# Copying the later heads' query stacks before the loads of the fourth pair's keys on the SP queue

## The chip, the cores and the metric

The kernel runs on all eight cores of one Trainium2 chip. Two cores share a batch: each takes every second query of it, and all weights. The metric is the device time of one launch in microseconds, set by the slowest of the eight cores.

## What is computed

A gated cross-attention with 16 heads and a gated feed-forward layer with a 2:4 sparsity step. Batch 4, 512 queries, 1601 keys, width 512.

```python
def _mha(q, k, v):
    ...
    scores = jnp.einsum('bhqd,bhkd->bhqk', qh, kh) / math.sqrt(hd)
    qi = jnp.arange(Sq)[:, None] + (Sk - Sq)
    ki = jnp.arange(Sk)[None, :]
    causal = ki <= qi
    scores = jnp.where(causal[None, None], scores, jnp.asarray(MASKED_BIAS, scores.dtype))
    attn = jax.nn.softmax(scores, axis=-1)
    out = jnp.einsum('bhqk,bhkd->bhqd', attn, vh)
...
x = x + jnp.tanh(g_xattn[0]) * _L0_xattn_ref(_layernorm(x, axis=-1), ctx_2048, ctx_2048)
x = x + jnp.tanh(g_ffn[0]) * _L0_ffn_ref(_layernorm(x, axis=-1), L0_ffn_w_gate, L0_ffn_w_up, L0_ffn_w_down)
```

The feed-forward layer is silu(x w_gate) times (x w_up); of each four neighbours the two of largest magnitude are kept, and the result is multiplied by w_down.

## The kernel before

**Precision.** Operands in 32-bit float are split into a rounded part (hi) and the rest (lo), and a product is made from three terms. For attention the three terms are stacked in the contraction: `k_stack` holds a head's keys as 96 partitions (hi, hi, lo, each 32 wide) and a row of ones, `q_stack` the queries as (hi, lo, hi) and a row with the negated maximum. So one matmul makes the whole product.

**Heads.** The 16 heads are 8 pairs, `u` from 0 to 7. The two heads of pair 0 are done one after the other ("alone", 7 steps each, lines L668 to L673 on ScalarE, L1079 and L1102 on TensorE). From `u = 1` the two heads of a pair are done together over 13 key tiles in 7 steps (ScalarE L727, TensorE L1119 and L1140). Beside the scores and values of pair `u`, TensorE makes the score chunks from which VectorE reads the maximum of pair `u + 1` (L1045 into `ps_max`, VectorE L811 and L808). In period `u = 1` the first of them is chunk 0 of pair 2.

**Keys.** The first four pairs (0 to 3) have their keys sent already three times over, in `k3`; the profile calls the tensor k and its buffer k_raw. `load_first(r)` loads the two heads of pair `r` in two DMAs of 600.8 KB into one half of the two-slot buffer `k3_raw`, so pairs 2 and 3 wait until the parts of pairs 0 and 1 have been taken out of it. ScalarE rounds a part (`round_first`, L610, into `k_stack`), GpSimd subtracts (`split_first`, L390) and raises `k3_lo_ready`. Pair 3's eight parts stand on ScalarE behind the exponentials of key tiles 1 to 8 of period `u = 1`: the order there is the exponentials of tiles 0 and 1, `copy_o_alone(1)` (L635), the first part of pair 3, the exponential of tile 2, the second part, and so on.

**Queries.** The queries of pairs 0 and 1 are turned into the stack directly. Those of pairs 2 to 7 are turned as whole groups of 128 columns (`turn_groups`), rounded into `qT_hi` and `qT_lo` (L604, and VectorE `rest_groups`, L798, which raises `qg_lo_ready` twice), and then `fill_queries` copies them to their partitions of `q_stack` by 12 DMAs from on-chip memory to on-chip memory of 96 KB each. `q_loaded[0]` counts the first six (`j` 0 and 1: pairs 2, 4 and 6), `q_loaded[1]` the last six (pairs 3, 5 and 7). TensorE waits for all of `q_loaded[0]` ahead of chunk 0 of pair 2, and for all of `q_loaded[1]` ahead of chunk 0 of pair 3:

```python
if u in (2, 3) and i == 0:

    pe.wait_ge(q_loaded[u % 2], 16 * STACK_DMAS)
    pe.wait_ge(ones_copied, 16)
```

**What sets the order.** Every engine's list is written out by hand, and an engine takes its list strictly in order. All loads of the attention are issued by the SP queue, so a wait in its list holds up every load behind it. Behind the part that is changed stand the keys of groups 2 and 3 (`load_k`, which wait for pair 2's parts) and the first two weight pieces.

Of the kernel before, what the change touches and what calls it, by code (L numbers as in the profile page):

```python
# [45 lines left out]
def build(nc, SK, x, k3, kT, v, consts, g_xattn, g_ffn, w_gate, w_up, w_down, out):  # L46
    SQ, D = x.shape
    JB, _, PIECE = w_gate.shape
    M = PIECE // D
    QT = SQ // P  # L50
# [90 lines left out]
    with ExitStack() as es, ExitStack() as attention, ExitStack() as ffn:  # L141
# [84 lines left out]
        def w_raw(q):  # L226

            i = q % W_SLOTS
            if i < FIRST_SLOTS:
                return w_early_raw[:, i, :]  # L230
            return w_mid_raw[:, i - FIRST_SLOTS, :] if i < EARLY_SLOTS else w_late_raw[:, i - EARLY_SLOTS, :]
# [90 lines left out]
        def wait_slot(eng, q):  # L322

            if q >= W_SLOTS:
                kind, j = ORDER[q - W_SLOTS]
                eng.wait_ge(*((gate_ready, 2 * j + 2), (up_ready, 2 * j + 2), (kept_used, j + 1))[kind])
            elif q == EARLY_SLOTS:
                eng.wait_ge(s_ready, exp_of(PAIRS - 1, KT - 1) + 1)
# [10 lines left out]
        def exp_of(u, kt):  # L339

            return ALONE * len(STEPS) + KT * (u - 1) + kt
# [12 lines left out]
        def wait_middle(eng):  # L354

            for r in range(2):
                wait_stack(eng, G - 1, r)
                eng.wait_ge(q_loaded[r], 16 * STACK_DMAS)
# [7 lines left out]
        def later(g):  # L366

            return g - FIRST // 2
# [11 lines left out]
        def parts_until(r, hh, key):  # L380

            return 1 + max(i for i, p in enumerate(FIRST_PARTS) if p[:2] == (r, hh) and p[2] < key)
# [26 lines left out]
        @block.sync  # L409
        def _(sp):  # L410
            def load_first(r):

                if r >= 2:

                    sp.wait_ge(k3_lo_ready, parts_until(r - 2, 1, SK))
                for hh in range(2):
                    sp.dma_start(k3_raw[:, r % 2, hh, :], k3[r, :, hh, :]).then_inc(k3_loaded[r % 2][hh], 16)

            def load_k(g):

                sp.wait_ge(k3_lo_ready, parts_until(2, 1, SK))
                sp.dma_start(kT_raw[:, later(g), :], kT_v[g]).then_inc(k_loaded[later(g)], 16)

            def load_v(g):
                if g >= 2:

                    sp.wait_ge(pv_done, exp_of(2 * g - 3, KT - 1) + 1)
                sp.dma_start(v_ones[:, g % 2, :, :, :], v[g]).then_inc(v_loaded[g % 2], 16)

            def fill_stack(g):  # L430

                sp.wait_ge(k_hi_ready, 2 * later(g) + 2)
                sp.wait_ge(k_lo_ready, 2 * later(g) + 2)
                for j in range(HG):

                    sp.wait_ge(s_ready, exp_of(2 * (g - 2) + j // 2, KT - 1) + 1)
                    for n, part in enumerate((kT_hi, kT_hi, kT_lo)):
                        sp.dma_start(k_stack[HD * n:HD * n + HD, HG * (g % 2) + j, :].bitcast(F32),
                                     part[HD * j:HD * j + HD, :].bitcast(F32)).then_inc(stack_loaded[g % 2][j // 2], 16)

            def fill_queries():

                sp.wait_ge(qg_lo_ready, len(QG_BANKS))
                for j in range(HG):
                    for n, part in enumerate((qT_hi, qT_lo, qT_hi)):
                        to = q_stack[HD * n:HD * n + HD, HG:, :].rearrange("p (g j) q -> p j g q", j=HG)[:, j]
                        sp.dma_start(to.bitcast(F32), part[HD * j:HD * j + HD, :, :].bitcast(F32)
                                     ).then_inc(q_loaded[j // 2], 16)

            def load_w(q):  # L450
                kind, j = ORDER[q]
                wait_slot(sp, q)
                sp.dma_start(w_raw(q), (w_gate, w_up, w_down)[kind][j]).then_inc(w_loaded[q % W_SLOTS], 16)

            sp.dma_start(x_sb[:, 0, :], x_v[:, 0, :]).then_inc(x_loaded[0], 16)
            load_first(0)
            load_first(1)
            load_v(0)
            load_v(1)

            sp.wait_ge(ones_set, 1)
            sp.dma_start(k_stack[3 * HD:3 * HD + 1, HG:, :].bitcast(F32), k_stack[3 * HD:3 * HD + 1, 0:HG, :].bitcast(F32)
                         ).then_inc(ones_copied, 16)
            load_first(2)
            load_first(3)
            fill_queries()
            for g in range(FIRST // 2, G):
                load_k(g)
            for q in range(FIRST_SLOTS // 2):
                load_w(q)  # L470
            for g in range(FIRST // 2, G):
                fill_stack(g)
                load_v(g)
                if g == FIRST // 2:
                    for q in range(FIRST_SLOTS // 2, FIRST_SLOTS):
                        load_w(q)
            wait_middle(sp)
            for q in range(FIRST_SLOTS, PIECES):
                load_w(q)
            for i, (_bank, t, a, b, _first) in enumerate(DOWN_LAST):  # L480

                sp.wait_ge(y_ready, i + 1)
                sp.dma_start(out_v[t, :, a:b], x_sb[:, t, a:b]).then_inc(y_stored, 16)
            sp.wait_ge(y_stored, 16 * len(DOWN_LAST))
# [894 lines left out]
```

## Time and profile before

| | us |
|---|---|
| median of 2 runs | 211.97 (210.01 to 213.93) |
| profiled execution | 212.92 |
| span of its slowest core (core 3) | 211.1 |
| spans of cores 0, 1, 2, 4, 5, 6 | 206.1 to 206.8 |
| spans of cores 3 and 7 | 211.1 and 210.4 |

The span is the time between a core's first and last instruction; the profiled execution's own time is 1.82 us above the span of its slowest core. The profile is of core 3. Matmul times are modelled at their ends, and a busy TensorE is not TensorE at its peak.

### The profile page before, as it was taken

How to read it: one execution, taken by the hardware profiler on the slowest of the kernel's cores; microseconds unless marked ns; L12 is line 12 of the kernel's file. 1: busy time of each engine (PE TensorE's matmuls, PEld its weight loads, DVE VectorE, ACT ScalarE, POOL GpSimd, SP SyncE). 2: the span in 40 equal slices, each digit the busy share in tenths (PEclk: the TensorE clock that was granted, in tenths of full speed). 3: DMA queues.
4: the chain of work that ended last, by engine and by line, in shares of the span. 5: the costliest groups of instructions: out<-in, count | busy, mean ns of one | idle time of the engine just before them, and what ended most of it. 6: DMA issues, size and time to landing. Idle time of an engine off the chain costs nothing.

```text
span 211.1 us, 3840 instructions; the slowest of 8 cores (206.1 to 211.1 us)
## 1 busy us (share of the span) xinstructions
PE 203.7 (96%) x1420; PEld 144.2 (68%) x1420; DVE 126.2 (60%) x333; ACT 130.5 (62%) x263; POOL 79.8 (38%) x66
## 2 busy tenths in 40 slices
PE   5999999799999999999999999999999999999994
PEld 1455555447665656666666665469999999988884
DVE  2667876446666775777657702483694296386722
ACT  2189877755886785876758678247666916963200
POOL 8199876465665069260632517100101000110000
PEclk9999999859999999999999999999999999999999
DMA  5999929899059799969200000540499999199002
GB/s 134 238 230 358 222 73 245 194 283 352 31 115 220 169 399 267 235 177 376 116 3 0 0 3 0 206 192 3 98 273 244 264 301 217 20 192 185 5 0 99
DMA packets 7898, 35.58 MB, mean 169 GB/s; under 512 B 1468, under 2 KB 2876, under 8 KB 5704
## 3 DMA queue, kind: packets, MB, share of 16 engines
q1 hardware_dynamic: 6584, 29.58, 47.4%
q0 software_dynamic: 720, 5.24, 12.5%
q10 hardware_dynamic: 576, 0.53, 1.0%
q8 instruction: 11, 0.18, 0.3%
q14 instruction: 7, 0.06, 0.1%
HBM read 28.69 MB, written 0.52 MB: 138 GB/s over the span
## 4 chain that ended last, share of the span: by engine, by line
PE 85%; DMA 4%; POOL 3%; DVE 3%; issue 2%; ACT 1%; SPq 0%; ACTq 0%; POOLq 0%
PE ps_o L1140 19%; PE ps_max L1045 14%; PE ps_max L1269 11%; PE ps_s L1269 11%; PE ps_o L1286 10%; PE ps_s L1119 9%; DMA k_raw<-k 4%; PE ps_o L1102 3%; POOL k_stack L390 3%; PE ps_s L1079 1%; PE ps_m L1054 1%; PE ps_max L1119 1%; PE ps_s L1129 1%; DVE xn L562 1%; PE ps_m L1286 1%
## 5 line engine op out<-in xcount | busy, mean ns | idle before, releaser
L811 DVE TENSOR_REDUCE max_part<-ps_max 128x1 f32<-128x512 f32 (+1 forms) x80 | 49.3, 647 | 21.8 <-PE ps_max L1045 21.3
L727 ACT ACTIVATE probs<-ps_s 128x512 f32<-128x512 f32 (+4 forms) x85 | 41.7, 531 | 23.0 <-PE ps_s L1119 12.6
L1045 PE MATMUL ps_max<-k_stack,q_stack 96*128 96x512 f32 (+2 forms) x112 | 45.6, 430 | 1.2 <-POOL k_stack L390 1.2
L1140 PE MATMUL ps_o<-probs,v_ones 128*33 128x256 f32 (+4 forms) x364 | 44.5, 364 | 0.0
L390 POOL TENSOR_TENSOR k_stack<-k_raw,k_stack 32x512 fp32r<-32x512 f32 (+4 forms) x25 | 31.4, 1273 | 15.3 <-ACT k_stack L610 15.0
L1045 PEld LDWEIGHTS ps_max<-k_stack,q_stack 96*128 96x128 f32 x112 | 20.6, 193 | 18.3 <-issue 8.8
L1140 PEld LDWEIGHTS ps_o<-probs,v_ones 128*33 128x33 f32 (+1 forms) x364 | 17.4, 112 | 17.1 <-issue 4.7
L1119 PE MATMUL ps_s<-q_stack,k_stack 97*128 97x256 f32 (+4 forms) x170 | 27.2, 278 | 0.2
L494 POOL TENSOR_TENSOR w_early_lo<-w_early_raw,w_early_hi 128x512 fp32r<-128x512 f32 x16 | 20.3, 1278 | 18.3 <-ACT w_early_hi L682 18.3
L1119 PEld LDWEIGHTS ps_s<-q_stack,k_stack 97*128 97x128 f32 (+1 forms) x170 | 24.4, 188 | 3.2 <-ACT probs L727 1.5
L682 ACT ACTIVATE w_early_hi<-w_early_raw 128x512 fp32r<-128x512 f32 x32 | 20.1, 627 | 0.3 <-DMA w_early_raw<-w_down 0.3
L808 DVE CUSTOM_DVE_ANT_0 hidden_out<-ps_max,consts_sb 128x322 f32<-128x322 f32 (+1 forms) x32 | 14.5, 455 | 8.9 <-PE ps_max L1045 8.8
L610 ACT ACTIVATE k_stack<-k_raw 96x512 fp32r<-96x512 f32 (+4 forms) x25 | 15.3, 623 | 5.2 <-DMA k_raw<-k 5.2
L1167 PE MATMUL ps_o<-warm 128*128 128x512 bf16 x53 | 16.0, 433 | 2.3 <-DVE ps_o L783 2.3
L531 POOL DMA_DIRECT2D w_early_lo<-w_down x4 | 3.4, 861 | 33.6 <-ACT w_early_lo L685 33.6
L494 POOL TENSOR_TENSOR w_mid_lo<-w_mid_raw,w_mid_hi 128x512 fp32r<-128x512 f32 x8 | 10.2, 1277 | 14.0 <-ACT w_mid_hi L682 14.0
L1167 PEld LDWEIGHTS ps_o<-warm 128*128 128x128 bf16 x53 | 5.6, 108 | 10.2 <-issue 4.5
L1286 PE MATMUL ps_o<-w_early_lo,kept_hi 128*128 128x512 f32 (+1 forms) x32 | 12.0, 376 | 0.0
L1286 PE MATMUL ps_o<-w_early_hi,kept_hi 128*128 128x512 f32 (+1 forms) x32 | 12.0, 376 | 0.0
L1286 PE MATMUL ps_o<-w_early_hi,kept_lo 128*128 128x512 f32 (+1 forms) x32 | 12.0, 376 | 0.0
L501 POOL TENSOR_TENSOR kT_lo<-kT_raw,kT_hi 128x1024 fp32r<-128x1024 f32 (+1 forms) x4 | 7.1, 1778 | 9.3 <-ACT kT_hi L590 9.3
L962 DVE SCALAR_TENSOR_TENSOR silu<-silu,ps_max 128x512 f32<-128x512 f32 x8 | 5.5, 685 | 8.5 <-ACT silu L762 8.5
(165 smaller groups left out, 400.0 us busy)
## 6 DMA issues: line engine op xcount, KB each, us to landing
k_raw<-k SPq DMA_DIRECT2D x8, 600.8 KB, 9.3
w_early_raw<-w_down SPq DMA_DIRECT2D x4, 1024.0 KB, 11.9
w_early_lo<-w_down POOLq DMA_DIRECT2D x4, 1024.0 KB, 10.5
v_ones<-v SPq DMA_DIRECT2D x4, 858.0 KB, 11.7
k_stack<-kT_hi SPq DMA_DIRECT2D x16, 200.2 KB, 4.4
w_early_raw<-w_gate SPq DMA_DIRECT2D x2, 1024.0 KB, 10.6
w_early_raw<-w_up SPq DMA_DIRECT2D x2, 1024.0 KB, 13.7
kT_raw<-kT SPq DMA_DIRECT2D x2, 801.0 KB, 8.4
```

The source lines that it names most:

```text
L390: eng.tensor_tensor(lo, k3_raw[2 * HD:3 * HD, r % 2, hh, a:b], lo.bitcast(F32), ALU.subtract).then_inc(k3_lo_ready, 1)
L494: pool.tensor_tensor(lo[:, s], w_raw(q)[:, s], hi[:, s].bitcast(F32), ALU.subtract).then_inc(w_lo_pool, 1)
L610: act.activation(k_stack[0:3 * HD, 2 * r + hh, a:b], k3_raw[:, r % 2, hh, a:b], ACT.Copy).then_inc(k3_hi_ready, 1)
L682: act.activation(hi[:, s], w_raw(q)[:, s], ACT.Copy).then_inc(w_hi_ready, 1)
L727: act.activation(probs[0:K, e % P_RING, :, q0:SQ], score_bank(u, kt)[0:K, :].rearrange("p (h q) -> p h q", h=2)[:, :, q0:SQ], ACT.Exp, sca ...
L811: dve.tensor_reduce(part, bank[:, 0:w], AX.X, ALU.max).then_inc(max_read, 1)
L1045: pe.matmul(bank[:, 0:w], q_stack[0:3 * HD, 2 * u + hh, P * t:P * t + P], k_stack[0:3 * HD, slot(2 * u + hh), a:a + w], start=True, stop=T ...
L1119: last = pe.matmul(bank[0:K, SQ * hh + q0:SQ * hh + SQ], k_stack[:, slot(h), P * kt:P * kt + K], q_stack[:, h, q0:], start=hh == 0, stop=h ...
L1140: last = pe.matmul(unit_bank(u)[64 * hh:64 * hh + VW, q0:SQ], v_ones[0:K, g % 2, kt, 2 * (u % 2) + hh, 0:VW], probs[0:K, e % P_RING, hh, q ...
L1167: pe.matmul(bank[:, :], warm[:, 0:P], warm[:, :], start=True, stop=True)
L1269: last = pe.matmul(bank[n % 2][:, SQ * mm:SQ * mm + SQ], w[:, c, 2 * d + mm, :], xx[:, c, :], start=mm == 0 and c == 0 and k == 0, stop=mm ...
L1286: last = pe.matmul(bank[:, 0:b - a], x[:, j, m, P * t:P * t + P], w[:, m, a:b], start=j == first and m == 0 and k == 0, stop=j == JB - 1 a ...
```

## The change

In the program of the SP queue, the call that copies the query stacks now stands between the loads of pair 2's and pair 3's keys. Nothing else differs; the other four engines have the same list as before.

```diff
@@ -462,8 +462,8 @@
             sp.dma_start(k_stack[3 * HD:3 * HD + 1, HG:, :].bitcast(F32), k_stack[3 * HD:3 * HD + 1, 0:HG, :].bitcast(F32)
                          ).then_inc(ones_copied, 16)
             load_first(2)
+            fill_queries()
             load_first(3)
-            fill_queries()
             for g in range(FIRST // 2, G):
                 load_k(g)
             for q in range(FIRST_SLOTS // 2):
```

The SP queue's list at this place, before. The first two rows are pair 2's keys, the next two pair 3's; the waits in brackets are those ahead of a row.

```order
L462 DMA k_stack<-k_stack 1x12x534 [waits ones_set]
L417 DMA k_raw<-k 96x1602 [waits k3_lo_ready]
L417 DMA k_raw<-k 96x1602
L417 DMA k_raw<-k 96x1602 [waits k3_lo_ready]
L417 DMA k_raw<-k 96x1602
L447 DMA q_stack<-qT_hi 32x3x256 [waits qg_lo_ready]
L447 DMA q_stack<-qT_lo 32x3x256
```

The same place after the change, and the difference around it. The minus and plus rows are the two loads of pair 3's keys with their wait.

```order
 L462 DMA k_stack<-k_stack 1x12x534 [waits ones_set]
-L417 DMA k_raw<-k 96x1602 [waits k3_lo_ready]
-L417 DMA k_raw<-k 96x1602
 L417 DMA k_raw<-k 96x1602 [waits k3_lo_ready]
 L417 DMA k_raw<-k 96x1602
...
 L447 DMA q_stack<-qT_lo 32x3x256
 L447 DMA q_stack<-qT_hi 32x3x256
+L417 DMA k_raw<-k 96x1602 [waits k3_lo_ready]
+L417 DMA k_raw<-k 96x1602
 L422 DMA kT_raw<-kT 128x1602 [waits k3_lo_ready] x2
```

The 12 copies have moved ahead of pair 3's two loads and of the wait for pair 1's parts; their own wait (`qg_lo_ready`) has moved ahead of those two loads.

## Rows read from the trace of the kernel before

**Rows 1.** Spans and mean granted TensorE clock of each core.

```profile
core 2: 206.1 us, clock 1.000
core 3: 211.1 us, clock 0.984
...
core 5: 206.7 us, clock 1.000
...
core 7: 210.4 us, clock 0.992
```

**Rows 2.** Busy time by stage, core 3: length, PE, PEld, DVE, ACT, POOL, PEclk, DMA, GB/s.

```profile
40.00:42.50 2.50, 2.50 (x12) 1.42 (x13) 2.48 (x6) 2.15 (x5) 1.17 (x1) 0.72 0.45 146
42.50:45.00 2.50, 2.50 (x12) 1.44 (x9) 0.80 (x2) 0.59 (x2) 2.15 (x3) 0.50 1.02 315
...
47.50:50.00 2.50, 2.50 (x19) 2.02 (x17) 0.69 (x1) 1.36 (x3) 0.95 (x2) 0.92 0.95 297
```

**Rows 3.** Timeline of core 3, PE: start, length, line, operation, idle before.

```profile
39.43 0.69 PE L1045 MATMUL ps_max<-k_stack,q_stack 96*128 96x512 f32 x2 [1.15 <-POOL k_stack L390]
```

**Rows 4.** The parts of `k_stack` and the SP queue on core 3.

```profile
30.92 1.66 POOL L390 TENSOR_TENSOR k_stack<-k_raw,k_stack 32x322 fp32r<-32x322 f32 x2
...
28.22 0.74 SPq L447 DMA_DIRECT2D q_stack<-qT_hi  x1
29.00 1.81 SPq L447 DMA_DIRECT2D q_stack<-qT_lo  x1
...
33.09 1.22 SPq L447 DMA_DIRECT2D q_stack<-qT_hi  x2
...
36.88 0.59 SPq L447 DMA_DIRECT2D q_stack<-qT_hi  x1
```

**Rows 5.** The query copy issued at 33.09 on core 3: us to landing, min/median/max.

```profile
DMA to landing us min/median/max: 6.3/6.3/6.3
```

**Rows 6.** Core 5: landing of the copy issued at 31.35, and its PE.

```profile
DMA to landing us min/median/max: 6.5/6.5/6.5
...
37.23 0.74 PE L1119 MATMUL ps_s<-q_stack,k_stack 97*128 97x256 f32 x4
37.91 0.70 PE L1045 MATMUL ps_max<-k_stack,q_stack 96*128 96x512 f32 x2
```

**Rows 7.** When the later heads' queries are ready: core 3, then core 5.

```profile
23.69 0.41 DVE L798 TENSOR_TENSOR qT_lo<-ps_m,qT_hi 128x256 fp32r<-128x256 f32 x1
23.36 0.41 DVE L798 TENSOR_TENSOR qT_lo<-ps_m,qT_hi 128x256 fp32r<-128x256 f32 x1
```

**Rows 8.** First, sixth (with seventh) and last query copy on core 5's SP queue.

```profile
27.90 0.74 SPq L447 DMA_DIRECT2D q_stack<-qT_hi  x1
...
31.35 1.22 SPq L447 DMA_DIRECT2D q_stack<-qT_hi  x2
...
35.15 0.59 SPq L447 DMA_DIRECT2D q_stack<-qT_hi  x1
```

**Rows 9.** Core 3's DMA engines from 24.1 to 37.5 us in 40 slices, busy tenths.

```profile
DMA  9999794300000000065698968978999869999999
```

**Rows 10.** Landing of the first load of pair 3: core 3, then core 5.

```profile
DMA to landing us min/median/max: 6.7/6.7/6.7
...
DMA to landing us min/median/max: 5.3/5.3/5.3
```

**Rows 11.** Timeline of ACT around pair 3's first part: core 3, then core 5.

```profile
40.63 0.62 ACT L610 ACTIVATE k_stack<-k_raw 96x512 fp32r<-96x512 f32 x1
...
39.11 0.62 ACT L610 ACTIVATE k_stack<-k_raw 96x512 fp32r<-96x512 f32 x1
40.63 0.58 ACT L727 ACTIVATE probs<-ps_s 128x512 f32<-128x512 f32 x1
```

**Rows 12.** Core 5's PE at the scores of tiles 4 and 5; core 7's PE at the wait.

```profile
41.52 0.64 PE L1119 MATMUL ps_s<-q_stack,k_stack 97*128 97x256 f32 x4
...
40.00 0.70 PE L1045 MATMUL ps_max<-k_stack,q_stack 96*128 96x512 f32 x2 [1.22 <-POOL k_stack L390]
```

## The prediction

> **What bounds the kernel now.** The table of cores comes first. Six cores end at 206.1 to 206.8 us with a granted TensorE clock of 1.000; core 3 needs 211.1 and core 7 needs 210.4, with 0.984 and 0.992 [rows 1]. The metric is the slowest core's, so the question is what cores 3 and 7 do that the others don't. The page's list of engines shows TensorE busy nearly all the time on every core, so a core's end moves only with TensorE's idle time and its clock.
>
> The table by stage answers for core 3. From 40.0 us on the granted clock reads 0.72, 0.50, 0.50 and 0.92 in four stretches of 2.5 us (the third is as the second) [rows 2], and 1.00 elsewhere; 0.50 is the lower of its two levels, 1.2 in place of 2.4 GHz. The clock so lost is 2.5 x (0.28 + 0.50 + 0.50 + 0.08) = 3.4 us. The timeline names the place: the first two chunks of pair 2 begin at 39.43, after 1.15 us without work, so the scores of pair 1's first tiles ended at 38.28 [rows 3].
>
> The profile puts this wait down to a part that GpSimd makes at L390. That doesn't fit: the chunks need only pair 2's first head, and the last two of its four parts end at 32.58 [rows 4]. The other thing TensorE waits for here is the six query copies of `q_loaded[0]`. The order of the copies is hi, lo, hi for each of four steps, so the sixth is the first of the two issued from 33.09 on; it lands 6.3 us after its issue, at 39.4 [rows 4, 5]. The chunk starts at 39.43. So **the query copies, not the keys, end the wait**. Core 7 has the same gap: 1.22 us without work, until 40.00 [rows 12]. On core 5 the sixth copy is issued at 31.35 and lands 6.5 us later, at about 37.9, as TensorE ends its scores at 37.97; it goes on without a gap [rows 6, 8]. The good cores pass by some 0.1 us.
>
> **What the change removes.** The copies' data are ready when VectorE's second L798 ends: 23.69 + 0.41 = 24.10 on core 3, 23.77 on core 5 [rows 7]. Before, SP stood then in the wait for pair 1's parts and began the copies at 28.22 and 27.90 [rows 4, 8]. Now it waits only for L798, so the copies begin 4.1 us earlier on both. The sixth is then issued at 33.09 - 4.1 = 29.0 on core 3 and, with the same 6.3 us, lands at 35.3, 3 us ahead of the need at 38.28. The 1.15 us go. Pair 2's keys still stand ahead of the copies, so nothing that TensorE needs before 38.28 is late. The copies also find free transfer engines: core 3's are empty from about 26.8 to 29.8 (the slices with 0, 0.335 us each) [rows 9], a hole that pair 3's loads can't fill as they are issued only just ahead of the copies. What is next late at this place is nothing that I can find: scores, keys and the `ps_max` banks are all ready.
>
> With the gap gone, I expect the clock to stay at 1.00 as it does on the six cores that pass the same place without one. The lower clock begins right behind the gap on both cores that have it and on no other [rows 1, 2, 12]. The Trainium skill, "TensorE: Matmul & The Clock Gate", Part 1, says that activity holds the throttle released and its absence brings it back; the rows above agree, with 0.50 after the gap.
>
> **What the change adds.** Pair 3's two loads go behind 12 copies. Issuing the 12 takes 27.90 to 35.74 = 7.84 us on core 5 [rows 8], and 28.22 to 37.47 = 9.25 us on core 3, which has one issue of 1.81 among them [rows 4]. So pair 3's loads, which stood just ahead of the first copy, are now issued at 23.77 + 7.84 = 31.6 on core 5 and at 24.10 + 9.25 = 33.4 on core 3: some 4 to 5 us later. The wait for pair 1's parts is long over. The first load took 6.7 us to land on core 3 and 5.3 on core 5 [rows 10]. That makes 40.1 and 36.9 us, with core 5's time for core 3 38.7.
>
> Who needs it: ScalarE's first part of pair 3. On core 5 it starts at 39.11 [rows 11], so 2.2 us are to spare (0.8 with 6.7 us). On core 3 it stood at 40.63 [rows 11], behind `copy_o_alone`, which needs values that TensorE makes behind the gap; without the 1.15 us it stands at about 39.5. So there the key is between 0.8 us early and 0.6 us late. Being late by up to 0.6 costs nothing: on core 5 the exponential of tile 3 ends at 40.63 + 0.58 = 41.21, and the scores of tile 5, the first to wait for it, are the second half of the group that begins at 41.52, about 41.8 [rows 11, 12]. That is a cover of 0.6 us. If it is used up, ScalarE's list holds back the exponentials and TensorE waits. Pair 3's second head is needed only some 4 us after the first. The loads of `load_k` and the first weight pieces keep their waits and their place, and stand well ahead of the part of the list that reads them (periods 1 and 3 on ScalarE); they cost nothing. I take 0 for the whole addition, with 0.6 us of wait on the worst core as its other end.
>
> A page would make this addition smaller. By the Trainium skill, "DMA: Bandwidth & Descriptors", Anatomy of one DMA, a transfer takes about 2.0 us plus its bytes over 436 GB/s; estimated from that page, 3.4 us for a load of 600.8 KB, and pair 3's first head would land at 36.8 on core 3. The rows have 5.3 to 6.7, as two loads and copies run at once, and the sum goes by them.
>
> **The sum.** Core 3: 211.1 - 1.15 - 3.4 = 206.6 us, or from the other side, core 5's 206.7 plus the 0.31 us by which core 3 ends those scores later (38.28 against 37.97) = 207.0. Core 7 ends them at 40.00 - 1.22 = 38.78, 0.81 us behind core 5 [rows 3, 6, 12]; this lag is there ahead of the change and stays: 206.7 + 0.81 = 207.5. Core 2 shows that such a shift carries to the end, early there and 206.1. So the slowest core needs about 207.5 us. With the profiled execution's 1.82 us around the span: **209.3 us**, 3.6 below that execution's 212.92 and 1.3% below the median of 211.97. The two runs before lie 3.9 us apart, about as much as this loss; the faster one, 210.01, may be one in which no core lost its clock. So the sum stays near the lower end of what this kernel already does: the gain is that it does so in each run.
>
> **The rivals.**
> *The clock is lost all the same.* If cores 3 and 7 lose the 3.4 or so for another reason, only the gap of 1.15 us goes: 212.92 - 1.15 = 211.8; with a short wait for late keys (1 us on ScalarE, less the cover of 0.6) on a late core, it would be the same. For it: two cores only, and what a short gap does to the clock is read from these two alone. Against it: both, and no other, had the gap just ahead. Range 210.5 to 212.
> *The keys come late* (slower than before). The copies are now issued behind pair 2's loads while the transfer engines are full until 26.8 [rows 9]. If a full queue makes issues long, as the one of 1.81 us did, and 12 copies take 1.0 us each on average, they end at 36.1; the first key lands 6.7 later, at 42.8, 3.3 behind its need at 39.5. Less the cover, TensorE waits 2.7 us, and loses 3.4 by the clock: 207.0 + 2.7 + 3.4 + 1.82 = 214.9 on a core like 3, 215.4 to 217 on one as late as core 7 or with the second load as slow. It decides from about 0.75 to 0.8 us for a copy up: there the landing passes the cover. Against it: before, the copies followed right behind two loads and still took 7.84 / 12 = 0.65 to 9.25 / 12 = 0.77.
> *More than forecast.* If the start is as early as core 2's on all cores and the lag of core 7 was of that one execution: 206.1 to 206.8 + 1.82 = 207.9 to 208.6, and a baseline nearer to the slower of its two runs would call this over 2%.
> *Nothing changes*, as the copies were no wait at all: the landing at 39.4 speaks against it; in with the first rival.
>
> **How the numbers follow.** Forecast (208.3 to 210.3) 0.62; more than forecast 0.13; clock lost all the same, or no change 0.18; keys late 0.07. Without the last and the outer edge of the others, the range is 207.8 to 211.8. Two per cent of 211.97 is 4.2 us, about what a measurement of this kernel can tell from no change: faster by over 2% is below 207.7, slower above 216.2. The forecast lies within; with the spread of the baseline I give faster 0.2, same 0.75, slower 0.05.
>
> **What would show it.** Right: SP's first L447 at about 24.1 and pair 3's L417 at 31.5 to 33.5; no idle time of TensorE before L1045 near 38 on any core; clocks of 1.000; spans of 206 to 207.5. Wrong: ScalarE idle before its L610 near 39.5, put down to k_raw, and TensorE idle before L1119 near 42; or a clock under 1 with no gap ahead of it.

## The result and the profile after

| | before | after |
|---|---|---|
| median, us | 212.53 (34 runs) | 210.25 (35 runs) |
| lowest, us | 209.81 | 209.53 |
| profiled execution, us | 212.92 | 210.12 |
| span of its slowest core, us | 211.1 (core 3) | 208.3 (core 2) |

The ratio after to before is 0.994 [0.992, 0.996]; by the medians it is 0.989. The ratio leaves out each kernel's executions over 1.5% above its own fastest, 14 of 34 before (above 212.96) and one of 35 after (233.39 us, a slow state that either kernel can fall into, which all counts of cores below leave out too). In the executions of the kernel before whose cores were listed, all those above 212.96 have a core with a lowered clock, so the ratio drops a part of what the change removes. The change makes the kernel faster by 0.6 to 1.1%. Forecast were 209.3 us and a gain of 1.3%.

The table of cores of the kernel after:

```profile
core 2: 208.3 us, clock 1.000
core 3: 207.4 us, clock 1.000
...
core 7: 206.6 us, clock 1.000
```

Against [rows 1], every clock is 1.000. The slowest core is neither of those of before. Below, a core is said to have lost clock when its mean granted clock over the span is under 0.995; this one has not.

TensorE on core 3 where before it had the gap, and the stages behind it (length, PE, PEld, DVE, ACT, POOL, PEclk, DMA, GB/s):

```profile
38.19 0.74 PE L1119 MATMUL ps_s<-q_stack,k_stack 97*128 97x256 f32 x4
38.77 0.63 PE L1045 MATMUL ps_max<-k_stack,q_stack 96*128 96x512 f32 x2
```

```profile
37.50:40.00 2.50, 2.41 (x18) 1.66 (x18) 0.72 (x2) 2.36 (x7) 1.57 (x2) 1.00 0.87 198
40.00:42.50 2.50, 2.50 (x17) 1.34 (x16) 2.18 (x6) 2.44 (x6) 1.83 (x2) 1.00 0.65 149
42.50:45.00 2.50, 2.50 (x19) 1.59 (x18) 1.78 (x5) 1.92 (x5) 2.50 (x4) 1.00 0.95 274
```

The chunk starts under the end of the scores; 39.43 with 1.15 idle [rows 3] became 38.77 with none. PEclk reads 1.00 where it read 0.72 and 0.50 [rows 2], and the same stretches of 2.5 us hold 17 and 19 matmuls where they held 12. No core has a gap there.

The SP queue of core 2, the latest core (start, time to issue, line):

```profile
24.34 0.74 SPq L447 DMA_DIRECT2D q_stack<-qT_hi  x1
...
27.09 2.29 SPq L447 DMA_DIRECT2D q_stack<-qT_lo  x1
29.42 1.25 SPq L447 DMA_DIRECT2D q_stack<-qT_hi  x2
...
33.95 1.06 SPq L417 DMA_DIRECT2D k_raw<-k  x2
```

Landings on core 2, in us from the issue, of the sixth copy (issued at 29.42) and of pair 3's first load (issued at 33.95):

```profile
DMA to landing us min/median/max: 2.2/2.2/2.2
...
DMA to landing us min/median/max: 6.6/6.6/6.6
```

The copies start at once when their data are ready. The sixth lands at 31.6, over 6 us ahead of its need, since it now takes 2.2 us and not 6.3 [rows 5], with no load issued just ahead of it. One issue takes 2.29 us, so pair 3's loads go out at 33.95; on the other cores that is 32.5 to 33.3.

What this costs core 2: ScalarE and TensorE there, with idle time in brackets.

```profile
39.28 0.39 ACT L635 ACTIVATE oT<-ps_o 97x256 f32<-97x256 f32 x1
40.61 0.63 ACT L610 ACTIVATE k_stack<-k_raw 96x512 fp32r<-96x512 f32 x1 [0.94 <-DMA k_raw<-k]
...
42.15 0.58 ACT L727 ACTIVATE probs<-ps_s 128x512 f32<-128x512 f32 x1
...
42.78 0.51 PE L1119 MATMUL ps_s<-q_stack,k_stack 97*128 97x256 f32 x2 [0.50 <-ACT probs L727]
```

The key lands at 40.6 and ScalarE has stood 0.94 us. The second exponential behind the late part ends at 42.15 + 0.58 = 42.73, and TensorE's scores wait for it, 0.50 us. Core 4 has a wait of 0.19 of that kind on ScalarE, the other six none.

Core 2 loses a second piece much later. Its chain of work in the feed-forward layer (start, length, what), and TensorE at the point where the chain comes back to it:

```profile
145.74 2.89 PE ps_s L1269 x24
...
148.65 12.62 DMA w_early_raw<-w_down
...
161.29 0.64 ACT w_early_hi L682
...
171.22 0.61 DVE silu L962
...
171.96 3.11 PE ps_max L1269 x24
```

```profile
171.96 0.36 PE L1269 MATMUL ps_max<-xT_hi,w_late_hi 128*128 128x256 f32 x1 [0.30 <-DVE silu L962]
```

A piece of `w_down`, the last weight of the feed-forward layer, takes 12.6 us to arrive, ScalarE rounds it late, VectorE's chain behind it ends late, and TensorE stands 0.30 us. Core 3 has such pieces in 11.1 us (the median) and a chain of TensorE alone from 136.06 to its last matmul.

These two explain why core 2 ends last. It begins the scores of pair 1 at 37.77, core 3 at 38.19, so it leads by 0.42. At the values of L1140 behind the wait it is 0.35 behind (43.57 against 43.22), and still 0.35 at the group of L1269 at 148.63 (core 3: 148.28). So 0.77 are lost at the late key, 0.50 of them as idle time. By the start of L1286 (183.71 and 182.84) it is 0.87 behind: another 0.52, the wait of 0.30 and a first group behind it of 3.11 in place of 2.88. Without both, core 2 would end at 207.0, core 3 would be the slowest with 207.4, and the execution would have taken 209.2.

### The profile page after: what moved, and what is told of

It reads as the page before. It is cut to its first block, busy times and chain, and to the rows that moved or that the text cites. A ratio compares the mean times of both kernels' runs of the same rounds, so it can differ in the third digit from the quotient of the medians.

```text
span 208.3 us, 3838 instructions; the slowest of 8 cores (206.4 to 208.3 us)
## 1 busy us (share of the span) xinstructions
PE 201.0 (96%) x1418; PEld 142.9 (69%) x1420; DVE 126.2 (61%) x333; ACT 130.5 (63%) x263; POOL 79.8 (38%) x66
## 4 chain that ended last, share of the span: by engine, by line
PE 72%; DMA 9%; DVE 8%; SPq 4%; ACT 4%; issue 2%; ACTq 0%; DVEq 0%
PE ps_o L1140 18%; PE ps_max L1045 11%; PE ps_o L1286 10%; PE ps_s L1119 9%; PE ps_o L1167 6%; DMA w_early_raw<-w_down 6%; PE ps_max L1269 6%; PE ps_s L1269 6%; SPq L447 4%; DMA k_raw<-k 3%; DVE max_part L811 1%; ACT w_early_lo L685 1%; PE ps_max L1119 1%; PE ps_m L1054 1%; PE ps_s L1129 1%
## 5 line engine op out<-in xcount | busy, mean ns | idle before, releaser
L1045 PE MATMUL ps_max<-k_stack,q_stack 96*128 96x512 f32 (+2 forms) x112 | 44.6, 421 | 0.3 <-DVE max_part L811 0.2
L1140 PE MATMUL ps_o<-probs,v_ones 128*33 128x256 f32 (+4 forms) x364 | 42.7, 353 | 0.0
L1045 PEld LDWEIGHTS ps_max<-k_stack,q_stack 96*128 96x128 f32 x112 | 20.2, 188 | 16.2 <-issue 7.5
L1140 PEld LDWEIGHTS ps_o<-probs,v_ones 128*33 128x33 f32 (+1 forms) x364 | 17.1, 110 | 16.2 <-issue 4.2
L1286 PE MATMUL ps_o<-w_early_lo,kept_hi 128*128 128x512 f32 (+1 forms) x32 | 12.0, 376 | 0.0
L1286 PE MATMUL ps_o<-w_early_hi,kept_hi 128*128 128x512 f32 (+1 forms) x32 | 12.0, 376 | 0.0
L1286 PE MATMUL ps_o<-w_early_hi,kept_lo 128*128 128x512 f32 (+1 forms) x32 | 12.0, 376 | 0.0
## 6 DMA issues: line engine op xcount, KB each, us to landing
k_raw<-k SPq DMA_DIRECT2D x8, 600.8 KB, 8.6
w_early_lo<-w_down POOLq DMA_DIRECT2D x4, 1024.0 KB, 11.1
```

What stands on the lines that cost most here:

```text
L1045: pe.matmul(bank[:, 0:w], q_stack[0:3 * HD, 2 * u + hh, P * t:P * t + P], k_stack[0:3 * HD, slot(2 * u + hh), a:a + w], start=True, stop=T ...
L1140: last = pe.matmul(unit_bank(u)[64 * hh:64 * hh + VW, q0:SQ], v_ones[0:K, g % 2, kt, 2 * (u % 2) + hh, 0:VW], probs[0:K, e % P_RING, hh, q ...
L1286: last = pe.matmul(bank[:, 0:b - a], x[:, j, m, P * t:P * t + P], w[:, m, a:b], start=j == first and m == 0 and k == 0, stop=j == JB - 1 a ...
```

## The experiments

Times are medians. The ratio is against the kernel before, run on the same chip in turn. Three groups of kernels were run, each on one chip.

### The kernel before once more: how often is the clock lost?

No edit.

> The kernel before, unchanged, to have span and granted clock of each core in many executions. Theory A (a core loses its clock when the sixth copy is late): in most executions one or more cores show a mean clock of 0.98 to 0.993 with a span 3 to 5 us above the others, which cores differ from execution to execution, and executions without such a core take 209.5 to 210.5. Time near 212.5, no difference from the kernel before. Rival B (cores 3 and 7 are slow for a reason of their own): the low clock is found always on the same cores, in every execution.

Measured: 213.12 us, ratio 0.999 [0.994, 1.005]. In this run 10 of 11 executions had at least one core that lost clock, and 20 of 88 cores had. In 22 further executions of the same kernel on that chip, 21 had such a core; of the 176 cores, 42. It can be any core (number 4 eight times, number 2 three times). The clocks take few values: 39 of the 42 had 0.992, 0.984 or 0.976, which of such spans are 1.7, 3.4 and 5.1 us. Of the 22, those with such a core took 213.06 (median), the one without 210.48. On the third chip it was 14 of 20 executions and 24 of 160 cores, 212.24 against 210.59. The kernel after had no such core among 280; its lowest clock was 0.998.

The cores that lost no clock say something else. In these executions of the kernel before, the slowest of them ends at a median of 208.5 us on either chip. In [rows 1]'s execution it ended at 206.8, and the forecast put the slowest core at 207.5: that one execution had a narrower spread of the cores than most.

Cores and TensorE of its profiled execution:

```profile
core 1: 208.9 us, clock 0.992
core 2: 213.1 us, clock 0.976
...
core 5: 208.0 us, clock 1.000
```

```profile
38.84 0.70 PE L1045 MATMUL ps_max<-k_stack,q_stack 96*128 96x512 f32 x2 [0.74 <-POOL k_stack L390]
39.78 0.71 PE L1045 MATMUL ps_max<-k_stack,q_stack 96*128 96x512 f32 x2 [1.51 <-POOL k_stack L390]
39.23 0.71 PE L1045 MATMUL ps_max<-k_stack,q_stack 96*128 96x512 f32 x2 [0.48 <-issue]
```

The rows are cores 1, 2 and 5 in that order. A gap of 0.74 came with 1.7 us of lost clock, one of 1.51 with 5.1, one of 0.48 with none. The stages of core 2 behind its gap show where:

```profile
40.00:42.50 2.50, 2.50 (x11) 1.82 (x10) 1.70 (x4) 1.68 (x4) 0.80 (x1) 0.61 0.65 163
...
47.50:50.00 2.50, 2.50 (x11) 1.44 (x8) 0.61 (x2) 0.33 (x2) 1.31 (x2) 0.50 0.98 280
```

So the gap is no trait of cores 3 and 7. It can fall on any core, and a launch takes the worst of eight. The loss doesn't follow the length of the gap closely: in the execution of [rows 1], 1.15 us came with 3.4 on core 3 and 1.22 with 1.7 on core 7 (0.992).

### Matmuls in the gap: does the gap cost the clock, or only come with it?

```diff
 (against the kernel before)
+                if u == 2 and i == 0:
+                    pe.wait_ge(max_read, c - M_BANKS + 1)
+                    keep_warm(ps_max[c % M_BANKS], 5)
                 if u in (2, 3) and i == 0:
 
                     pe.wait_ge(q_loaded[u % 2], 16 * STACK_DMAS)
```

The order of copies and loads stays that of before, and so does the wait; five matmuls whose result is overwritten stand ahead of it, on every core.

> The kernel before, with five more matmuls on zeros (bf16, 128x512, as the kernel's other warming ones) on TensorE right ahead of the wait for the first six query copies; their result is overwritten. They take 5 x 0.22 = 1.1 us on every core whether it has a gap or not. Theory A (the lower clock is the price of the idle gap): no core falls below 0.997, the gap of 1.15 us is filled, all cores end near 206.7 + 1.1 to 207.5 + 1.1, time 209.7 to 210.5: less than before although each core has more work. Rival B (the clock falls for another reason, for instance by time or die): clocks of 0.98 to 0.99 stay, and the time is 1.1 us above before, 213.5.

Measured: 211.14 us (210.25 to 212.22), ratio 0.994 [0.991, 0.997]; none of 96 cores lost clock (the lowest has 0.998), where 42 of 176 did beside it without the added matmuls. The cores end at a median of 208.1, 0.9 later than those of the kernel before that lost no clock (207.2). TensorE on core 7, its latest, then the issue of its sixth copy with its landing:

```profile
38.07 0.74 PE L1122 MATMUL ps_s<-q_stack,k_stack 97*128 97x256 f32 x4
38.66 1.25 PE L1170 MATMUL ps_max<-warm 128*128 128x512 bf16 x5
40.01 0.73 PE L1048 MATMUL ps_max<-k_stack,q_stack 96*128 96x512 f32 x2
...
33.41 1.24 SPq L447 DMA_DIRECT2D q_stack<-qT_hi  x2
...
DMA to landing us min/median/max: 6.6/6.6/6.6
```

The sixth copy lands at 40.0, so the chunk begins no earlier than it would with a gap of about 1.3 us, yet the clock stays. Each core does about 1 us more and the kernel is still faster than before. That takes the rival "the clock is lost all the same" away: idle TensorE is the cause. The time is above the 209.7 to 210.5 expected. The price of 1.1 us for the matmuls was about right (0.9 measured); what was low is the slowest core, put at 207.5 without them, where the median above is 208.5.

### Pair 3's keys later still: what does their lateness cost?

```diff
 (against the kernel after)
             fill_queries()
+            load_w(0)
             load_first(3)
...
-            for q in range(FIRST_SLOTS // 2):
+            for q in range(1, FIRST_SLOTS // 2):
                 load_w(q)
```

The first weight piece is issued ahead of pair 3's keys.

> The changed kernel, with the first weight load (1 MB, w_gate) moved ahead of pair 3's key loads, so that these land some 3 to 4 us later still. Theory A (late keys): ScalarE waits 3.5 to 4.5 us for k_raw before the first part of pair 3 on every core, TensorE about 3 us less cover before L1119 near 42, and with such a gap the clock falls to 0.50 behind it and costs about 3.4 us more: spans 212 to 214, time 214 to 216. Rival B (ScalarE's wait is covered by slack): time under 211.5, ScalarE's wait without one on TensorE. Rival D (the wait is there, the clock stays): spans near 210, time 212.

Measured: 219.02 us (216.99 to 219.7), ratio 1.028 [1.016, 1.040]. Its cores, then ScalarE on core 3, then stages of core 3:

```profile
core 2: 209.2 us, clock 1.000
core 3: 217.0 us, clock 0.969
core 4: 215.5 us, clock 0.968
```

```profile
43.97 0.63 ACT L611 ACTIVATE k_stack<-k_raw 96x512 fp32r<-96x512 f32 x1 [4.13 <-DMA k_raw<-k]
```

```profile
47.50:50.00 2.50, 2.50 (x11) 1.12 (x11) 0.80 (x3) 0.74 (x2) 2.41 (x3) 0.50 1.02 370
...
57.50:60.00 2.50, 2.50 (x17) 1.24 (x15) 0.78 (x5) 0.72 (x3) 0.72 (x1) 0.70 0.00 0
```

TensorE on core 2 and on core 4 at the wait that follows from the late key:

```profile
43.20 0.50 PE L1120 MATMUL ps_s<-q_stack,k_stack 97*128 97x256 f32 x2 [1.79 <-ACT probs L728]
```

```profile
42.95 0.80 PE L1120 MATMUL ps_s<-q_stack,k_stack 97*128 97x256 f32 x2 [1.58 <-ACT probs L728]
```

The path from key to ScalarE to TensorE is the one that the prediction named, but the time is 3 us above the upper end of what was expected: the clock falls for longer than on any core of the 22 executions of the kernel before on this chip, up to 6.9 us in all (216.6 x 0.032 on core 6). The cores don't answer alike to like gaps: 1.79 us on core 2 cost no clock and 209.2, 1.58 on core 4 cost 215.5.

### Only the six copies that are needed first: is the rest of the move worth anything?

```diff
 (against the kernel after)
-            def fill_queries():
+            def fill_queries(heads):
...
-                for j in range(HG):
+                for j in heads:
...
             load_first(2)
-            fill_queries()
+            fill_queries(range(HG // 2))
             load_first(3)
+            fill_queries(range(HG // 2, HG))
```

> The changed kernel, but pair 3's two key loads stand between the sixth and the seventh query copy: six copies (q_loaded[0]), the two loads, six copies (q_loaded[1]). Theory A (late keys: what is left above the clean time in the changed kernel is ScalarE waiting for pair 3's first key behind 12 copies): the loads are issued about 4 us earlier (near 29 instead of 33.9 on a core like core 2), land near 36, ScalarE's first part of pair 3 finds its key on every core, and the slowest core falls from 208.3 to about 207.3; time about 209.3, 0.9 us or 0.4% below the changed kernel, 1.5% below the kernel before. The first six copies still land by 36, so the gap does not come back. Rival B (the rest is the lag with which cores start, and the late key is covered): the spans of the slowest core stay at 208 to 209 and the time at 210.2. Rival C (the last six copies are now late for pair 3's chunks near 50 us): a new TensorE wait before L1045 there, time above 210.2.

Measured: 209.79 us (209.23 to 210.16), ratio 0.988 [0.983, 0.993]; no core of 48 lost clock, and in the profiled execution no core's ScalarE waits for `k_raw` at pair 3's first part and no core has a gap. Its latest core, 7, in the SP queue and on ScalarE:

```profile
30.21 1.04 SPq L417 DMA_DIRECT2D k_raw<-k  x2
...
40.83 0.63 ACT L611 ACTIVATE k_stack<-k_raw 96x512 fp32r<-96x512 f32 x1
```

Pair 3's keys are issued over 2 us earlier than after the change. The core is late for another reason, the first key part of all, here beside core 6 of the same execution (206.4 us):

```profile
10.89 1.72 ACT L611 ACTIVATE k_stack<-k_raw 96x512 fp32r<-96x512 f32 x3 [6.14 <-DMA k_raw<-k]
...
8.45 1.72 ACT L611 ACTIVATE k_stack<-k_raw 96x512 fp32r<-96x512 f32 x3 [4.42 <-DMA k_raw<-k]
```

It lands 2.4 us later on core 7, and 2.0 of them are left at the end (208.4).

### Need the key one tile later: is that wait the cost?

```diff
 (against the kernel after)
-        ROUND_AT = (1, 2, 3, 4, 5, 6, 7, 8)
+        ROUND_AT = (2, 3, 4, 5, 6, 7, 8, 9)
```

The SP queue stays as after the change; ScalarE's eight parts of pair 3 stand behind the exponential of one key tile later each. The second group of kernels held this, the kernel after and the split once more. On that chip four cores had a granted clock of 0.986 throughout, with every kernel.

> The changed kernel, unchanged, on one chip with the two that follow. Theory A: no core with a low clock; cores with a late pair-3 key end above 208; time 210.2 to 210.4.

> The changed kernel with no DMA moved: on ScalarE the eight parts of pair 3 stand behind key tiles 2 to 9 of period 1 in place of 1 to 8, so the first is needed about 1 us later. Theory A (ScalarE's list is held by pair 3's first key): the wait of up to 1 us at this part goes, TensorE doesn't wait before its scores near 42, the share of undisturbed cores above 208 falls, and the time falls by 0.3 to 0.5 us against the changed kernel, as with the loads moved. Rival B (the first experiment's gain is chance, or comes from the emptier transfer queue and not from the wait): the time stays that of the changed kernel. Rival E (the last part, behind tile 9, is now late for pair 3's chunks or for the next keys): a new wait near 52 us and a longer time.

> The first experiment again (six copies, pair 3's loads, six copies), for more executions beside the changed kernel. Theory A: 209.6 to 209.9, 0.4 us or 0.2% under the changed kernel; undisturbed cores above 208 are about 1 in 16 in place of 1 in 5. Rival B: no difference from the changed kernel beyond 0.1 us; then its first result was chance.

Measured: the change again 210.94, ratio 0.990 [0.984, 0.996]; the later need 210.53, ratio 0.989 [0.984, 0.993], with no wait of ScalarE for `k_raw`; the split 210.74, ratio 0.992 [0.989, 0.996]. By the means the later need lies 0.50 +- 0.49 below the change and the split 0.01 +- 0.56 above it. The first points the right way, the second says nothing. So all three went to a third chip.

> The changed kernel once more, beside the next two, since half of the chip of the last comparison ran at a granted clock of 0.986 throughout. Theory A: no core with a clock under 0.99 unless its whole die shows it; the share of undisturbed cores above 208 near 0.2; time 210.2 to 210.4.

> The changed kernel with pair 3's parts one key tile later on ScalarE, no DMA moved, once more. Theory A: share of undisturbed cores above 208 near 0.06, time 0.3 to 0.5 us below the changed kernel beside it. Rival B: as the changed kernel.

> Six copies, pair 3's loads, six copies, once more. Theory A: as the one before, 0.3 to 0.5 us below the changed kernel. Rival B: as the changed kernel.

| third chip | median, us | ratio to before (211.97) | against the change, us |
|---|---|---|---|
| the change | 210.40 | 0.994 [0.991, 0.997] | |
| need one tile later | 209.63 | 0.990 [0.985, 0.994] | -0.71 +- 0.44 |
| split | 210.01 | 0.992 [0.989, 0.995] | -0.37 +- 0.32 |

The change's latest core there, 3, with 208.4 us and a clock of 1.000, repeats core 2's rows:

```profile
40.70 0.63 ACT L610 ACTIVATE k_stack<-k_raw 96x512 fp32r<-96x512 f32 x1 [1.01 <-DMA k_raw<-k]
...
42.87 0.51 PE L1119 MATMUL ps_s<-q_stack,k_stack 97*128 97x256 f32 x2 [0.49 <-ACT probs L727]
```

With the later need, core 4, the latest, goes on without a wait:

```profile
40.17 0.60 ACT L727 ACTIVATE probs<-ps_s 128x512 f32<-128x512 f32 x1
40.66 0.62 ACT L610 ACTIVATE k_stack<-k_raw 96x512 fp32r<-96x512 f32 x1
```

In the three profiled executions with the change, ScalarE waits for `k_raw` at this part on 6 of 24 cores (0.2 to 1.0 us). With either edit it does so on none, of 24 cores with the split and 16 with the later need.

On the third chip, where no core of these three kernels lost clock, 13 of 88 cores (15%) end above 208 us with the change, 2 of 48 (4%) with the later need, 6 of 80 (8%) with the split. Over all chips, with the cores that lost clock left out, it is 70 of 392 (18%), 3 of 72 (4%) and 11 of 164 (7%); the chips aren't equally represented in these. Two different edits that share only this, that ScalarE doesn't wait for the key, both lower the time on the third chip. The later need, which moves no transfer, lowers it on the second chip too, though barely clear of the noise. So the wait for the key is a cost of the change. On the second and third chip its size is 0.5 and 0.7 us by the later need, and nothing and 0.4 by the split; with it gone the kernel takes 209.6 to 210.0 on the third chip.

## Why the prediction went as it did

**What bounded the kernel: right in kind, short in extent.** The idle time before L1045 and the lowered clock behind it made the slowest core. That the copies end that idle time and not the keys is shown by the change itself, which leaves pair 2's keys where they were. But the text took cores 3 and 7 for the case, from one execution. It is any core, 15 to 24% of them, in 70 to 95% of the launches.

**What the change removes: right.** The copies begin at 23.7 to 24.8, the gap is gone, and no core of 280 lost clock. The sixth copy landed at 31.6 on core 2 and not at the 35.3 forecast for core 3: its 6.3 us had come with two loads ahead of it, and without them it takes 2.2. The Trainium skill, "DMA: Bandwidth & Descriptors", Anatomy of one DMA, has about 2.0 us and the bytes over 436 GB/s, fitted to DMAs that GpSimd issues, while these are issued by SP. An estimate from it for 96 KB is 2.2 us, and the trace now agrees, with 2.2.

**The clock goes with the gap: right,** and shown twice, by 280 cores after the change and by the matmuls in the gap. Its price was read from core 3 as 3.4 us; core 7 had lost 1.7, and it goes to 5.1 when the kernel before is run again, and to 6.9 in the kernel with later keys.

**What the change adds: here it failed, by size.** The loads were put at 31.6 to 33.4, the first landing at 36.9 to 40.1; they were 32.5 to 33.95 and 38.2 to 40.6. The step that missed is "I take 0 for the whole addition, with 0.6 us of wait on the worst core as its other end", with its cover of 0.6 us. On core 2 the wait on ScalarE was 0.94, on the third chip's core 3 1.01; of that 0.50 and 0.49 reached TensorE as idle time, so the cover was some 0.45 to 0.5, and 0.77 us were lost on core 2 in place of 0. I had priced the wait with core 3's slow issue of 1.81; a slow issue of 2.29 (1.96 on the third chip's core 3) on a core that needs the key earlier (core 2's scores begin at 37.77) was not in the sum. It need happen on one core of eight only. Without the wait the time is lower by 0.71 +- 0.44 us on the third chip (the later need).

**The sum: low by a second term too.** The slowest core was to need 207.5, by one execution's lag. Without its two waits the profiled execution would indeed have been 209.2. But that lag is smaller than the usual one: the slowest core that lost no clock ends at a median of 208.5 with the kernel before, and where no core waits for the key, at 207.8 (later need, third chip), 208.0 and 208.2 (split). So some 0.3 to 0.7 us would have been missing even with the key in time. A part of it is a wait that no step had. The second wait, for `w_down`, is no part of the change: core 6 of the kernel before, run again, has 0.16 us of it. It hits only cores that get that weight in 12.1 us or more, though not all of those, and among them the slowest in five of the six profiled executions without a lost clock that I compared at this place; in [rows 1]'s execution no core had it. It is worth 0.5 us on core 2; its weight over many executions was not measured.

**The ratio.** The forecast of 1.3% took 211.97 as the base. By the medians the gain is 1.1%, by the ratio 0.6%, as its base, the mean of the 20 executions of the kernel before that it keeps, is 211.6. That is 0.4 us of the miss. The other 0.95 us, 210.25 in place of 209.3, are the two terms above: the wait for the key, and the lag with the wait for `w_down` in it.

**The rivals.** "The clock is lost all the same" fell. "The keys come late" was in place in its path, and its condition, 0.75 to 0.8 us for a copy, was met on core 2, by a single slow issue: 33.95 - 24.34 = 9.61 us, 0.80 for each of twelve, and a wait a third of a microsecond past the 0.6 of cover; the full case is the kernel with later keys, which took 219 where the rival said 214.9 to 217, as the clock loses more than 3.4 on some cores there. "More than forecast" went the other way: the lag of core 7 was not large for one execution but small.

**Still open.** Why one issue on SP takes 1.3 to 2.3 us on each core. A full queue, which the text proposed, doesn't fit the second half of it on core 2: the issue lasts from 27.09 to 29.38, and the transfer engines are empty from 28.3 to 30.0 (the slices with 0; 24.1 to 34 us in 40 slices).

```profile
DMA  5999714866939738500000007839569387494782
```

Open also is why the first key load lands between 8 and 11 us, which sets the lag of a core from the start, and whether a shorter wait for `w_down` would show in the time; neither was tried. And it is open why gaps of like length cost one core no clock and another 6.9 us (1.79 and 1.58 us of idle time, with later keys).

## What to carry to other kernels

When a lower clock follows a short wait of TensorE, price the wait at its length plus whole steps of lost clock, and look for it on every core and in several executions: with eight cores and the slowest one counting, what strikes a core one time in six strikes most launches. When a transfer is moved ahead of another on a queue, move only what the deadline needs (six copies of twelve here), and put a cover against the slowest issue seen on any core, not against the usual one. Once the large loss is gone, small waits set the end (here two), and a sum that takes its end from one execution's good cores is low by them; take the slowest undisturbed core of many executions.

## What the runs showed of the chip that I had not expected

- The lost clock comes mostly in steps of about 1.7 us: 1.7, 3.4, 5.1 before, 6.7 to 6.9 with later keys. A gap of 0.74 us was enough for one step; 0.48 and once 1.79 us cost none, and 1.22 us cost less than 1.15.
- Five matmuls of 1.25 us together, in place of the idle time, keep the clock at 0.998 or more on 96 of 96 cores.
- A copy of 96 KB within the chip landed 2.2 us after its issue with only other copies ahead, and 6.3 us after it behind two loads of 600.8 KB.
- The issue of a single small copy held the SP queue for 2.29 us, the last 1.1 of them while no transfer ran.
